# Projection stage of a Mamba-style block: per-channel constants of a group copied to one fixed place before its turns

## The chip, the cores and the metric

One core of a Trainium2 chip runs the whole program. The metric is device time in microseconds (us) from the first to the last instruction of one execution. Before the change it is 3418.48 us, the median of 3 runs (3416.52 to 3418.85). The profiled execution took 3417.97 us itself, and its trace spans 3416.0 us.

## What is computed

A layer in three parts, each added to its input: a cross attention of 64 sequences of 64 tokens against a context, a state-space mixer, and a token-wise mixing with a top-8 router. The change is in the mixer, which is, cut to what matters here:

```
proj = hidden @ in_proj_w.T                       # 512 -> gate (4096), hbc (6144), dt (64)
conv[t] = conv_bias + sum_k pad(hbc)[t+k] * conv_weight[:, k]     # 4 taps for each channel
xBC  = silu(conv)                                 # x (4096), B (8 x 128), C (8 x 128)
y    = scan(dt, A, B, C, x) + x * D               # D: one skip factor for each head
out  = (rmsnorm(y) * norm_weight * silu(gate)) @ out_proj_w.T
```

The per-channel constants of the mixer are 4 taps and a bias for each of the 6144 channels, and a skip factor for each head (64 channels).

## The kernel before, in words

**Order of the work.** Five engines have their own instruction lists, written out by hand, and meet at semaphores only. The program has an attention stage (its line numbers end near 690), a short stage for dt and the scan's factors, then the projection stage (tensors from line 695, engine code from 766 to 1125), and at the end the router stage. No planner orders anything: an engine takes its list in order and stops at a wait until that wait is met.

**The projection stage** has 8 groups (`g`) of channels. A group has 8 turns, one for each tile of 512 tokens, so there are 64 turns. Each engine has a loop over the groups and in it a loop of 4 rounds (`j`) with two turns written out: the first (`par` 0, called an even turn here) and the second (`par` 1, an odd turn). An address or a wait value that depends on `g` or `j` is worked out in registers of the engine's own sequencer. `it` counts the turns over all groups.

**TensorE (PE)** in a turn (`c_pe_turn`, L866): 64x64 matmuls of the scan's output for the turn before (`heads_out`, L801), ten projections of 12 matmuls each (`project`, L786) into banks 0 to 2 by turns, 16 matmuls of B by C (L837), transposes of the four x tiles (`turn_x`, L850), sums for the norm (L810, L816) and four products of 12 matmuls with the output weights (L826). `turn_x(it, 0)` comes after the seventh projection (`project(..., 6)`) and waits for `silu(2)` of the same turn.

**ScalarE (ACT)** in a turn (`c_act_turn`, L917), for each of the six channel tiles n (B, C and four of x): `tap(n)` (L926) multiplies a projection by the last tap, adds the bias and writes a buffer of three (`cv`); `silu(n)` (L931) turns the finished convolution into `bc` or `xs`. Beside these: gates (L939), skip terms `x * D` (`skip(t)`, L947), and the preparation of later weights (L259, L260, L267, L214, L215).

**VectorE (DVE)** in a turn (`c_dve_turn`, L1029): `conv(n)` (L1043) adds the other three taps, three instructions each, every one waiting for the one before it; in between lie the sums of y (L982), the gating (L988), scans (L1056), products (L1064, L1049) and the addition of the output (L1026). In order: `y_add(0)`, `conv(0)`, `y_add(1)`, `y_gate`, `scan(0)`, `conv(1)`, `scan(1)`, `scan(2)`, `conv(2)`, and so on.

So the chain from the first projection of a turn to `turn_x(it, 0)` is: L786, `tap(0)`, `conv(0)`, the DVE list down to `conv(2)`, `silu(2)`, L850.

**The constants** lie for all groups in three tensors: `cw` (taps, 24 words for each group and partition), `cb` (biases, 6 words), `dsk` (skip factors, 4 words). Every use in a turn takes its word at a place that depends on `g`:

```
act.activation(cv[:, n % 3, :], bank[PLACE[n] % 3][:, :], ACT.Identity, bias=cb[:, bass.ds(i, 1)],
               scale=cw[:, bass.ds(i, 1), 3])                       # tap(n), i = g * CT + n
dve.scalar_tensor_tensor(..., scalar=cw[:, bass.ds(i, 1), tap], ...)  # conv(n), three of them
act.activation(y[:, t, :], xs[:, t, :], ACT.Copy, scale=dsk[:, bass.ds(g * 4 + t, 1)])  # skip(t)
```

**At the beginning of a group** DVE waits for the taps' scaling by GpSimd (`w_tap`), then works out the scale of the next group's weights from a sum by PE (`dve_bound`, L224 to L245: seven very small instructions, most of them waiting for the one before), and GpSimd multiplies the next group's taps by it (`pool_taps`, L252). ACT waits for `w_tap` alone.

**At the start of the program** SyncE (SP) issues the loads one after the other: eye, `cw`, `cb`, `dsk` and the norm weights at L1423, with one semaphore (`more_in`) that DVE, ACT and GpSimd wait for.

Of the kernel before, what the change touches and what calls it, by code (L numbers as in the profile page):

```python
# [8 lines left out]
ALU = mybir.AluOpType  # L9
ACT = mybir.ActivationFunctionType  # L10
AX_X = mybir.AxisListType.X

P = 128
BATCH, SEQ, DM = 64, 64, 512
KT = DM // P
PAIRS = BATCH * SEQ // P
TILES = 8
# [4 lines left out]
H, HP, N_ST, G = 64, 64, 128, 8  # L22
HG = H // G
CT = 6
# [30 lines left out]

def build(nc, x, ctx_in, mask, w_all, w_dt, conv_w, conv_b, dt_bias, a_log, d_skip, norm_w,
          w_router, b_router, e_bias, ident_in, parity_in, eye_in, out, xt_d, da_d, w_d, wo_d):
# [4 lines left out]
    with ExitStack() as ctx:  # L62
        def sb(name, shape):
            return ctx.enter_context(nc.sbuf_tensor(name, shape, F32))
# [4 lines left out]
        def signal(name, per, credit=0):  # L69
            return Signal(sem(name), per, credit)  # L70

        bank = [ctx.enter_context(nc.psum_tensor(f"bank{i}", [P, 512], F32)) for i in range(8)]
# [5 lines left out]
        eye = sb("eye", [P, TOK])  # L78
        half_neg = sb("half_neg", [P, 4])
        dt_tok = sb("dt_tok", [P, PAIRS, H])  # L80
        cw = sb("cw", [P, (G + 1) * CT, 4])
        cb = sb("cb", [P, G * CT])
        dsk = sb("dsk", [P, G * 4])
        nw = sb("nw", [P, (G + 2) * 4])
        small = sb("small", [P, 64])
        wo_unscale = sb("wo_unscale", [P, G + 1])
        w_unscale = sb("w_unscale", [P, G + 1])
# [25 lines left out]
        more_in = sem("more_in")  # L113
        N_MORE = 16 * 5
        half_set = sem("half_set")
        v_zero = sem("v_zero")
        ones_set = sem("ones_set")
        stand = sem("stand")
# [61 lines left out]
        w_tap = signal("w_tap", 1)  # L180
# [6 lines left out]
        def one(v, n):  # L187
            return v[:, bass.ds(n, 1)]
# [58 lines left out]
        def pool_taps(pool, group):  # L247

            pool.wait_ge(w_sc.sem, w_sc.at(group, 4))
            pool.sem_inc(stand, 1)  # L250
            taps = cw[:, bass.ds(group * CT, CT), :]
            pool.tensor_tensor(taps, taps, one(w_unscale, group).unsqueeze(2).broadcast_to([P, CT, 4]), ALU.mult) \  # L252
                .then_inc(w_tap.sem, 1)
# [444 lines left out]
        xs = view(4, TOK)  # L698
        yn = halves(view(2, 4, TOK // 2))
        gs0 = view(4, TOK)  # L700
        cv = view(3, TOK)
        sq = view(TOK)
        assert used[0] >= b_end
        y = view(4, TOK)
# [46 lines left out]
        c_o = signal("c_o", 4)  # L751
        c_tap = signal("c_tap", CT)
        c_silu = signal("c_silu", CT)
        c_gate = signal("c_gate", GATES, GATES)
        c_sq = signal("c_sq", 1)
        c_ssum = signal("c_ssum", 2)
        c_xd = signal("c_xd", 4, 4)
# [12 lines left out]
        PLACE = {n: at for at, n in enumerate(ORDER)}  # L770
# [88 lines left out]
        def c_dve_group(dve, g):  # L859
            dve.wait_ge(w_tap.sem, w_tap.at(g, 1))  # L860
            dve_bound(dve, g + 1, bank[3][:, 256:256 + 2 * TILES])

        def c_act_group(act, g):
            act.wait_ge(w_tap.sem, w_tap.at(g, 1))

# [51 lines left out]
        def c_act_turn(act, g, j, par):  # L917
            it = g * TILES + j * 2 + par

            def tap(n):  # L920
                i = g * CT + n
                act.wait_ge(c_proj.sem, c_proj.at(it, PLACE[n] + 1))
                if n >= 3:
                    act.wait_ge(c_silu.sem, c_silu.at(it, n - 2))
                act.sem_inc(stand, 1)
                act.activation(cv[:, n % 3, :], bank[PLACE[n] % 3][:, :], ACT.Identity, bias=cb[:, bass.ds(i, 1)],  # L926
                               scale=cw[:, bass.ds(i, 1), 3]).then_inc(c_tap.sem, 1)

# [13 lines left out]
            def skip(t):  # L942
                act.wait_ge(c_silu.sem, c_silu.at(it, 3 + t))
                if t == 0:
                    act.wait_ge(c_ssum.sem, c_ssum.at(it, 2))
                act.sem_inc(stand, 1)
                act.activation(y[:, t, :], xs[:, t, :], ACT.Copy, scale=dsk[:, bass.ds(g * 4 + t, 1)]).then_inc(c_xd.sem, 1)  # L947

# [80 lines left out]
        def c_dve_turn(dve, g, j, par):  # L1029
# [3 lines left out]
            def conv(n):  # L1033
                i = g * CT + n
                h = bank[PLACE[n] % 3][:, :].rearrange("p (b t) -> p b t", t=SEQ)
                o = cv[:, n % 3, :].rearrange("p (b t) -> p b t", t=SEQ)
                for tap in range(3):
                    s = 3 - tap
                    if tap == 0:
                        dve.wait_ge(c_tap.sem, c_tap.at(it, n + 1))  # L1040
                    else:
                        dve.wait_ge(c_conv.sem, c_conv.at(it, 3 * n + tap))
                    dve.scalar_tensor_tensor(out=o[:, :, s:], in0=h[:, :, 0:SEQ - s], scalar=cw[:, bass.ds(i, 1), tap],  # L1043
                                             in1=o[:, :, s:], op0=ALU.mult, op1=ALU.add).then_inc(c_conv.sem, 1)
# [368 lines left out]
        def _(sp):  # L1413
# [6 lines left out]
            load_ctx(sp, 1, 1, first=True)  # L1420
            for dst, src in ((eye[:, :], eye_in), (cw[:, :, :], conv_w), (cb[:, :], conv_b), (dsk[:, :], d_skip),
                             (nw[:, :], norm_w)):
                sp.dma_start(dst, src).then_inc(more_in, 16)  # L1423
# [61 lines left out]
        def _(pool):  # L1485
# [37 lines left out]
            pool_residual(pool, PAIRS - 1, 1)  # L1523
            pool.wait_ge(more_in, N_MORE)
            pool_taps(pool, 0)
# [29 lines left out]
        def _(act):  # L1555
# [5 lines left out]
            act_norm(act, 1)  # L1561
            act.wait_ge(more_in, N_MORE)

# [295 lines left out]
```

## Time and profile before

| what | value |
|---|---|
| median of 3 runs | 3418.48 us (3416.52 to 3418.85) |
| profiled execution: own time / span of its trace | 3417.97 us / 3416.0 us |
| busy share over the span: PE, DVE, ACT, POOL | 94%, 80%, 57%, 27% |
| mean granted TensorE clock | 0.979 of full speed |
| projection stage, about | from 553 to 3270 us, 64 turns |

The busy share of an engine says how much of a stretch its instructions cover; PE's instructions overlap, and their ends are modelled.
### The profile page before, as it was taken

What the parts mean: (1) busy time and instruction counts of PE and PEld (TensorE: products, weight loads), DVE (VectorE), ACT (ScalarE), POOL (GpSimd) and SP (SyncE); (2) the same over time, 40 slices, a digit from 0 to 9 for tenths busy, and PEclk for the clock granted to TensorE, in tenths of its full rate; (3) what the DMA queues carried; (4) which work ended last, traced back from release to release, by engine and by line L of the source; (5) the groups of instructions that cost most, each with busy time, mean ns of one, the idle gap of its engine ahead of it and who ended that gap; (6) DMA issues with size and microseconds to landing.
All of it is one profiled execution on the core that took longest, in us unless ns stands there. A gap on an engine that the chain in (4) does not pass through costs nothing. (4 is left out here: it accounts for less than half of the span.)

```text
span 3416.0 us, 80018 instructions
## 1 busy us (share of the span) xinstructions
PE 3214.4 (94%) x27964; PEld 1747.9 (51%) x27964; DVE 2745.0 (80%) x4063; ACT 1931.4 (57%) x2938; POOL 926.1 (27%) x685
## 2 busy tenths in 40 slices
PE   7867878999999999999999999999999999999975
PEld 5655654555555555555555555555555555555543
DVE  8976997888888888888888888888888888888876
ACT  7877876555555555555555555555555555555545
POOL 7776841111111111111111111111111111211124
PEclk9988998999999999999999999999999999999988
DMA  2222125322332233224223422242223223322212
GB/s 79 60 62 74 32 93 157 95 84 83 112 94 81 81 116 90 81 81 124 81 81 81 124 81 81 81 124 81 81 82 124 81 81 87 118 81 81 69 34 86
DMA packets 141141, 299.48 MB, mean 88 GB/s; under 512 B 15009, under 2 KB 60705, under 8 KB 131873
## 3 DMA queue, kind: packets, MB, share of 16 engines
q1 hardware_dynamic: 138912, 290.44, 28.9%
q0 software_dynamic: 2176, 8.39, 0.7%
q8 instruction: 27, 0.44, 0.1%
q14 instruction: 26, 0.20, 0.0%
HBM read 247.93 MB, written 50.86 MB: 87 GB/s over the span
## 5 line engine op out<-in xcount | busy, mean ns | idle before, releaser
L786 PE MATMUL bank<-work 128*128 128x512 f16 x7680 | 1713.5, 380 | 0.0
L786 PEld LDWEIGHTS bank<-work 128*128 128x128 f16 x7680 | 736.6, 99 | 860.7 <-issue 2.7
L1043 DVE SCALAR_TENSOR_TENSOR work<-bank,cw,work 128x488 f32<-128x488 f32 (+2 forms) x1152 | 840.7, 730 | 207.4 <-ACT work L926 136.8
L826 PE MATMUL bank<-work 128*128 128x512 f16 x3120 | 707.9, 380 | 0.0
L931 ACT ACTIVATE work<-work 128x512 f32<-128x512 f32 x384 | 241.6, 629 | 736.3 <-DVE work L1043 735.7
L272 POOL TENSOR_TENSOR work<-work 128x896 f16<-128x896 f32 x72 | 165.2, 2294 | 1756.9 <-ACT work L267 1756.9
L926 ACT ACTIVATE work<-bank,cb,cw 128x512 f32<-128x512 f32 x384 | 297.2, 774 | 551.5 <-PE bank L786 551.5
L826 PEld LDWEIGHTS bank<-work 128*128 128x128 f16 x3120 | 305.9, 98 | 326.4 <-issue 3.6
L1056 DVE TENSOR_TENSOR_SCAN work<-work,eye 128x512 f32<-128x512 f32 x256 | 409.9, 1622 | 0.0
L1026 DVE SCALAR_TENSOR_TENSOR acc<-bank,work,acc 128x512 f32 x260 | 194.2, 747 | 221.0 <-PE bank L826 221.0
L405 POOL TENSOR_TENSOR work<-work,small 128x1024 f32<-128x1024 f32 x128 | 242.3, 1897 | 49.7 <-DVE small L394 49.6
L1049 DVE TENSOR_TENSOR work<-bank,dt_tok 128x512 f32<-128x512 f32 x256 | 174.1, 680 | 79.1 <-PE bank L850 79.1
L1104 POOL TENSOR_TENSOR work<-work 128x1024 f32<-128x1024 f32 x65 | 205.8, 3166 | 4.9 <-ACT work L908 2.6
L947 ACT ACTIVATE work<-work,dsk 128x512 f32<-128x512 f32 x256 | 182.5, 713 | 10.5 <-ACT work L931 6.6
L378 DVE SCALAR_TENSOR_TENSOR work<-bank,work 128x512 f32<-128x512 f32 x256 | 164.0, 682 | 27.6 <-PE bank L366 26.9
L982 DVE TENSOR_TENSOR work<-work,bank 128x512 f32<-128x512 f32 x260 | 166.3, 681 | 17.7 <-PE bank L801 16.0
L939 ACT ACTIVATE work<-bank,w_unscale 128x512 f32<-128x512 f32 x256 | 172.6, 674 | 1.6
L424 PE MATMUL bank<-ident,work 128*128 128x128 f32 x1024 | 153.2, 297 | 17.6 <-ACT work L411 9.5
L1064 DVE TENSOR_TENSOR work<-work,bank 128x512 f32<-128x512 f32 x256 | 167.3, 679 | 0.0
L1010 DVE SCALAR_TENSOR_TENSOR work<-work 128x1024 f16<-128x1024 f32 x130 | 163.5, 1299 | 1.5 <-ACT work L915 1.5
L850 PE MATMUL bank<-ident,work 128*128 128x128 f32 x1024 | 157.1, 276 | 6.5 <-ACT work L931 6.5
L801 PEld LDWEIGHTS bank<-work 64*64 64x64 f32 x8320 | 134.0, 135 | 51.6 <-issue 51.3
(147 smaller groups left out, 3376.2 us busy)
## 6 DMA issues: line engine op xcount, KB each, us to landing
work<-in_w_all SPq DMA_DIRECT2D x154, 448.0 KB, 4.3
work<-xt SPq DMA_DIRECT2D x64, 1024.0 KB, 4.8
work<-da SPq DMA_DIRECT2D x128, 512.0 KB, 7.0
w_split<-work SPq DMA_DIRECT2D x72, 320.0 KB, 7.1
work<-w_split SPq DMA_DIRECT2D x24, 512.0 KB, 4.2
wo_split<-work SPq DMA_DIRECT2D x72, 128.0 KB, 7.5
acc<-in_x SPq DMA_DIRECT2D x32, 256.0 KB, 3.4
work<-w_split SPq DMA_DIRECT2D x8, 1024.0 KB, 5.8
```

What stands on the lines that cost most here:

```text
L405: pool.tensor_tensor(heads, heads, low_of(half, part).unsqueeze(2).broadcast_to([P, 8, T_CTX]), ALU.subtract) \
L786: mm = pe.matmul(b[:, :], w_g[:, w_part, n, k, :], xT[:, par, x_part, k, :], start=s == 0, stop=s == len(steps) - 1)
L826: mm = pe.matmul(bank[6 + q % 2][:, :], yn[:, y_part, t, q * P:(q + 1) * P], w_o[:, w_part, t, :], start=s == 0, stop=s == len(steps) - 1)
L926: act.activation(cv[:, n % 3, :], bank[PLACE[n] % 3][:, :], ACT.Identity, bias=cb[:, bass.ds(i, 1)], scale=cw[:, bass.ds(i, 1), 3]).then_i ...
L931: act.activation(bc[:, n, :] if n < 2 else xs[:, n - 2, :], cv[:, n % 3, :], ACT.Silu) \
L939: act.activation(gs[par][:, n, :], bank[PLACE[CT + n] % 3][:, :], ACT.Silu, scale=one(w_unscale, g)).then_inc(c_gate.sem, 1)
L947: act.activation(y[:, t, :], xs[:, t, :], ACT.Copy, scale=dsk[:, bass.ds(g * 4 + t, 1)]).then_inc(c_xd.sem, 1)
L1026: dve.scalar_tensor_tensor(out=a, in0=bank[6 + q % 2][:, :], scalar=rs[:, q:q + 1], in1=a, op0=ALU.mult, op1=ALU.add).then_inc(c_acc.sem, 1)
L1043: dve.scalar_tensor_tensor(out=o[:, :, s:], in0=h[:, :, 0:SEQ - s], scalar=cw[:, bass.ds(i, 1), tap], in1=o[:, :, s:], op0=ALU.mult, op1=A ...
L1049: dve.tensor_tensor(dtx[:, :, t * P:(t + 1) * P].rearrange("p q (h c) -> p q h c", c=HP), bank[4 + t % 2][:, :].rearrange("p (q h c) -> p ...
L1056: dve.tensor_tensor_scan(mm_sb[:, q, :], da[:, q, :], eye[:, :], 0.0, ALU.mult, ALU.add) \
L1104: pool.tensor_tensor(y[:, 0:2, :], y[:, 0:2, :], y[:, 2:4, :], ALU.add).then_inc(c_ssum.sem, 1)
```

## The change

The three tensors become one, `con`, of 34 words for each group (24 taps, 6 biases, 4 skip factors) and with a padded ninth group; it is loaded by one DMA in place of three. At the beginning of a group, before `dve_bound`, DVE waits until the last skip term of the turn before is done, and copies the group's 34 words into a buffer `now`. DVE then waits for its own copy, and ACT waits for the copy where it waited for `w_tap`. All uses in the turns read `now` at addresses that are fixed when the program is built.

```diff
-        cw = sb("cw", [P, (G + 1) * CT, 4])
-        cb = sb("cb", [P, G * CT])
-        dsk = sb("dsk", [P, G * 4])
+        con = sb("con", [P, G + 1, CT * 4 + CT + 4])
+        now = sb("now", [P, CT * 4 + CT + 4])
...
-        N_MORE = 16 * 5
+        N_MORE = 16 * 3
...
-            taps = cw[:, bass.ds(group * CT, CT), :]
-            pool.tensor_tensor(taps, taps, one(w_unscale, group).unsqueeze(2).broadcast_to([P, CT, 4]), ALU.mult) \
+            taps = con[:, bass.ds(group, 1), 0:CT * 4]
+            pool.tensor_tensor(taps, taps, one(w_unscale, group).unsqueeze(2).broadcast_to([P, 1, CT * 4]), ALU.mult) \
                 .then_inc(w_tap.sem, 1)
...
+        c_now = signal("c_now", 1)
...
         def c_dve_group(dve, g):
             dve.wait_ge(w_tap.sem, w_tap.at(g, 1))
+            dve.sem_inc(stand, 1)
+            dve.wait_ge(c_xd.sem, c_xd.at(g * TILES - 1, 4))
+            dve.tensor_copy(now[:, :], con[:, bass.ds(g, 1), :].rearrange("p o n -> p (o n)")).then_inc(c_now.sem, 1)
+            dve.wait_ge(c_now.sem, c_now.at(g, 1))
+            dve.sem_inc(stand, 1)
             dve_bound(dve, g + 1, bank[3][:, 256:256 + 2 * TILES])
 
         def c_act_group(act, g):
-            act.wait_ge(w_tap.sem, w_tap.at(g, 1))
+            act.wait_ge(c_now.sem, c_now.at(g, 1))
+            act.sem_inc(stand, 1)
...
             def tap(n):
-                i = g * CT + n
...
-                act.activation(cv[:, n % 3, :], bank[PLACE[n] % 3][:, :], ACT.Identity, bias=cb[:, bass.ds(i, 1)],
-                               scale=cw[:, bass.ds(i, 1), 3]).then_inc(c_tap.sem, 1)
+                act.activation(cv[:, n % 3, :], bank[PLACE[n] % 3][:, :], ACT.Identity, bias=now[:, CT * 4 + n:CT * 4 + n + 1],
+                               scale=now[:, 4 * n + 3:4 * n + 4]).then_inc(c_tap.sem, 1)
...
-                act.activation(y[:, t, :], xs[:, t, :], ACT.Copy, scale=dsk[:, bass.ds(g * 4 + t, 1)]).then_inc(c_xd.sem, 1)
+                act.activation(y[:, t, :], xs[:, t, :], ACT.Copy, scale=now[:, CT * 5 + t:CT * 5 + t + 1]).then_inc(c_xd.sem, 1)
...
             def conv(n):
-                i = g * CT + n
...
-                    dve.scalar_tensor_tensor(out=o[:, :, s:], in0=h[:, :, 0:SEQ - s], scalar=cw[:, bass.ds(i, 1), tap],
+                    dve.scalar_tensor_tensor(out=o[:, :, s:], in0=h[:, :, 0:SEQ - s], scalar=now[:, 4 * n + tap:4 * n + tap + 1],
                                              in1=o[:, :, s:], op0=ALU.mult, op1=ALU.add).then_inc(c_conv.sem, 1)
...
-            for dst, src in ((eye[:, :], eye_in), (cw[:, :, :], conv_w), (cb[:, :], conv_b), (dsk[:, :], d_skip),
-                             (nw[:, :], norm_w)):
+            for dst, src in ((eye[:, :], eye_in), (con[:, :, :], per_group), (nw[:, :], norm_w)):
                 sp.dma_start(dst, src).then_inc(more_in, 16)
```

On the host the three arrays are laid side by side for each group; nothing else is changed there.

## Rows read from the trace of the kernel before

**Rows 1.** Stretch of the projection stage: span, busy us (count) by engine, clock.

```profile
560.00:3270.00 2710.00, 2703.54 (x21543) 1395.33 (x21534) 2192.65 (x2990) 1414.22 (x2048) 509.19 (x280) 1.00 0.31 91
```

**Rows 2.** Timeline of PE, one odd and one even turn (start, length).

```profile
937.74 1.16 PE L801 MATMUL bank<-work 64*64 64x64 f32 x64
...
953.20 0.69 PE L837 MATMUL bank<-work 128*64 128x64 f32 x16
...
959.00 0.60 PE L850 MATMUL bank<-ident,work 128*128 128x128 f32 x4
...
979.78 1.16 PE L801 MATMUL bank<-work 64*64 64x64 f32 x64
...
995.29 0.69 PE L837 MATMUL bank<-work 128*64 128x64 f32 x16
...
1001.47 0.65 PE L850 MATMUL bank<-ident,work 128*128 128x128 f32 x4 [0.20 <-ACT work L931]
...
1022.53 0.68 PE L801 MATMUL bank<-work 64*64 64x64 f32 x30
```

**Rows 3.** Who waited for ScalarE's silu (L931): us in total, times.

```profile
  PE bank L850: 6.5, 32
```

**Rows 4.** Timeline of ACT: first tap and silu(2) of the same two turns.

```profile
941.73 0.78 ACT L926 ACTIVATE work<-bank,cb,cw 128x512 f32<-128x512 f32 x1 [6.02 <-PE bank L786]
...
957.74 0.63 ACT L931 ACTIVATE work<-work 128x512 f32<-128x512 f32 x1 [2.54 <-DVE work L1043]
...
983.89 0.78 ACT L926 ACTIVATE work<-bank,cb,cw 128x512 f32<-128x512 f32 x1 [6.51 <-PE bank L786]
...
1000.71 0.63 ACT L931 ACTIVATE work<-work 128x512 f32<-128x512 f32 x1 [3.19 <-DVE work L1043]
```

**Rows 5.** Timeline of DVE: conv(0) of the same two turns.

```profile
942.54 2.27 DVE L1043 SCALAR_TENSOR_TENSOR work<-bank,cw,work 128x488 f32<-128x488 f32 x3 [2.21 <-ACT work L926]
...
984.83 0.72 DVE L1043 SCALAR_TENSOR_TENSOR work<-bank,cw,work 128x488 f32<-128x488 f32 x1 [2.42 <-ACT work L926]
985.72 0.73 DVE L1043 SCALAR_TENSOR_TENSOR work<-bank,cw,work 128x496 f32<-128x496 f32 x1 [0.16 <-DVE work L1043]
```

**Rows 6.** Register work of L1043 and L926: even turn, whole run (ns min/median/max, first start).

```profile
L1043 DVEq FUSED_REGOPS  x18: 57/60/81, 984.7 to 1016.9; - x18
...
L926 ACTq FUSED_REGOPS  x6: 74/79/79, 983.7 to 1013.9; - x6
...
L1043 DVEq FUSED_REGOPS  x576: 57/60/81, 560.5 to 3222.5; - x192
```

**Rows 7.** Timeline at the beginning of the second group: ACT, PE, DVE.

```profile
890.51 0.72 ACT L947 ACTIVATE work<-work,dsk 128x512 f32<-128x512 f32 x1
...
894.96 1.16 PE L801 MATMUL bank<-work 64*64 64x64 f32 x64
...
896.11 0.17 DVE L230 TENSOR_REDUCE work<-bank 128x2 f32<-128x16 f32 x1 [0.23 <-issue]
896.44 0.17 DVE L233 TENSOR_SCALAR work<-work 128x2 uint32<-128x2 uint32 x1 [0.15 <-DVE work L230]
...
898.18 1.28 DVE L982 TENSOR_TENSOR work<-work,bank 128x512 f32<-128x512 f32 x2 [0.22 <-issue]
900.02 0.73 DVE L1043 SCALAR_TENSOR_TENSOR work<-bank,cw,work 128x488 f32<-128x488 f32 x1 [0.56 <-ACT work L926]
```

**Rows 8.** Groups by line and form (count, busy us, mean ns).

```profile
L1043 DVE SCALAR_TENSOR_TENSOR work<-bank,cw,work 128x504 f32<-128x504 f32 x384 | 285.3, 743 | 35.0 <-DVE work L1043 4.9
...
L1026 DVE SCALAR_TENSOR_TENSOR acc<-bank,work,acc 128x512 f32 x256 | 191.2, 747 | 208.4 <-PE bank L826 208.4
```

**Rows 9.** Groups by line: TensorE's projections and output products (count, busy us, mean ns).

```profile
L786 PE MATMUL bank<-work 128*128 128x512 f16 x7680 | 1713.5, 380 | 0.0
...
L826 PE MATMUL bank<-work 128*128 128x512 f16 x3120 | 707.9, 380 | 0.0
```

**Rows 10.** Timeline of ACT at the program's start: its first softmax.

```profile
18.84 1.06 ACT L411 ACTIVATE work<-work 128x1024 f32<-128x1024 f32 x1 [7.68 <-POOL work L405]
```

More of the change, by code:

```diff
@@ L53, in at, with build @@
         return turn * self.per + (n + self.credit)
-def build(nc, x, ctx_in, mask, w_all, w_dt, conv_w, conv_b, dt_bias, a_log, d_skip, norm_w,
+def build(nc, x, ctx_in, mask, w_all, w_dt, per_group, dt_bias, a_log, norm_w,
           w_router, b_router, e_bias, ident_in, parity_in, eye_in, out, xt_d, da_d, w_d, wo_d):
@@ L1835 @@
         "w_dt": k_major(w[-H:][None])[0],
-        "conv_w": np.pad(channel_tiles(a["L0_attn_conv_weight"]), ((0, 0), (0, CT), (0, 0))),
-        "conv_b": channel_tiles(a["L0_attn_conv_bias"][:, None])[:, :, 0],
+        "per_group": np.pad(np.concatenate([
+            channel_tiles(a["L0_attn_conv_weight"]).reshape(P, G, CT * 4),
+            channel_tiles(a["L0_attn_conv_bias"][:, None]).reshape(P, G, CT),
+            np.repeat(a["L0_attn_D"], HP).reshape(G, 4, P).transpose(2, 0, 1)], 2), ((0, 0), (0, 1), (0, 0))),
         "dt_bias": a["L0_attn_dt_bias"][:, None], "a_log": a["L0_attn_A_log"][:, None],
-        "d_skip": np.repeat(a["L0_attn_D"], HP).reshape(G * 4, P).T,
         "norm_w": np.pad(a["L0_attn_norm_weight"].reshape(G * 4, P).T, ((0, 0), (0, 8))),
```

## The prediction

> **What bounds the kernel now.** I read the projection stage first: its 64 turns are most of the span, and the change touches nothing else but one load and an allocation. The busy shares of the stage's stretch say that TensorE works in 2703.5 of 2710.0 us at full granted clock [rows 1]. Read alone, that row says there is nothing to gain beyond 6.5 us, whatever happens on DVE and ACT.
>
> The timeline of PE says something else, and it is the view to trust here, since it holds starts and not modelled ends. The odd turn shown takes 979.78 - 937.74 = 42.04 us, the even one behind it 1022.53 - 979.78 = 42.75 us [rows 2]; the other turns repeat this pair (the last odd turn of a group is a little longer for the sum that PE forms there, the very first turn is longer for other reasons). Both turns hold the same matmuls. The even one is 0.71 us longer, 32 times: 22.7 us. The Trainium skill, Perfetto Trace Analysis, opening note, calls matmul busy time a bad metric because matmuls are pipelined; by busy time the loss would be 6.5 us, by starts 22.7.
>
> Where is it lost? Counted from the turn's own start, the transposes of x tile 0 (L850) begin at 21.26 in the odd and 21.69 in the even turn; in the even one PE stands idle until silu(2) (L931) ends [rows 2], and the list of who waited for L931 has exactly 32 such waits of TensorE in the whole run [rows 3]. silu(2) ends at 957.74 + 0.63 - 937.74 = 20.63 in the odd turn and at 1000.71 + 0.63 - 979.78 = 21.56 in the even one [rows 2, 4]; from its end to the transposes 0.13 us pass. So the odd turn has a reserve of 21.26 - 20.63 - 0.13 = 0.50 us, and the even turn is over its limit.
>
> Why is silu(2) 0.93 us later in even turns? tap(0) starts at 3.99 in the odd and 4.11 in the even turn: 0.12 later [rows 2, 4]. conv(0) starts at 4.80 against 5.05: another 0.13 [rows 2, 5]. Its three instructions follow without a visible gap in the odd turn, with 0.16 us in the even one [rows 5]. The even turn has 18 register computations at L1043 and 6 at L926; over the run L1043 has 576, which is 32 turns by 18, so odd turns have none: the addresses worked out in the first turn of a round are used again in the second [rows 6]. They do not run ahead: the first of L1043 starts at 984.7, when tap(0) has just ended (983.89 + 0.78 = 984.67) and DVE had long been idle [rows 4 to 6]. Each puts about 0.12 us between a wait that is met and the instruction behind it. On the chain to silu(2) there is one such step on ACT and seven on DVE (nine, less the first of conv(1) and of conv(2), which I take as covered by the DVE work ahead of them): 8 x 0.12 = 0.96, near the 0.93 measured.
>
> **The change part by part.** *Fixed addresses in the turns.* The register work at L1043, L926 and L947 goes. The even chain then has the odd one's times, silu(2) is due at about 20.63, and the stop of TensorE is gone; since only 0.38 of the 0.93 us must go for that (the 0.43 by which the transposes are late, less 0.05 that lies ahead of them), this does not hang on the last of the steps. What stays: the 16 matmuls L837 begin 15.46 after the odd and 15.51 after the even turn's start [rows 2], before any of this, for a reason on PE's own queue that the change leaves: 0.05. Of the 0.71, 0.38 is the stop itself and 0.28 comes behind it. That part is the open term: if it follows from the stop (the transposes after it take 0.65 instead of 0.60 [rows 2], and later tiles inherit the lateness of DVE), all of it goes; if it has its own cause, none. I take all, because even and odd turns differ in nothing else that I find. Gain: 0.66 x 32 = 21.1 us; bounds 0.38 x 32 = 12.2 and 0.71 x 32 = 22.7.
>
> *Time of the instructions themselves.* Reading a word at a fixed instead of a computed place: a DVE instruction of the same kind that already reads a fixed place takes 747 ns for 512 elements, L1043 743 for 504 [rows 8]. I take nothing either way.
>
> *Copy and wait at the beginning of a group.* The trace has no such copy. Nearest rows: two very small DVE instructions, the second waiting for the first, start 896.44 - 896.11 = 0.33 us apart [rows 7]. Low end one such step, 0.33; high end two, 0.66, for the two added waits and the address of the group. I take 0.5. Behind it on DVE's list stand dve_bound and y_add(0), which ends at 898.18 + 1.28 = 899.46; conv(0) then waited 0.56 for tap(0), until 900.02 [rows 7]. Without register work conv(0) could start 0.25 earlier, at 899.77, so 0.31 of that idle time is left to hide the copy. conv(0) comes 0.02 to 0.35 late, inside silu(2)'s reserve of 0.50: cost nothing. Were the cover gone, each 0.1 us costs 0.8 us over eight groups. The other waits: the last skip term ends at 890.51 + 0.72 = 891.23, almost 5 us before DVE comes to it; ACT, which now waits for the copy with tap(0) queued behind it, has it by about 896.11 + 0.66 = 896.77; tap(0), which starts 984.83 - 983.89 = 0.94 ahead of conv(0), cannot start before 900.02 - 0.94 - 0.12 = 898.96 for its projection [rows 4, 5, 7]. PE waits for the first step of dve_bound only ahead of L837, 15 us into the turn [rows 2]; GpSimd's taps are for the next group, 8 turns on.
>
> *Loads.* Two DMA issues fewer on SP move the loads behind them forward by under 1 us. ACT's first softmax waits 7.68 us for GpSimd, not for a load [rows 10]: nothing.
>
> **The sum.** -21.1 us. The profiled execution took 3417.97 us, 0.5 below the median of the runs; against the median, 3418.48 - 21.1 = 3397.4 us. With TensorE without a stop in either kind of turn, nothing on ACT or DVE is late next; the limit is then the matmuls.
>
> **Rivals.** *Only part of it goes.* The 0.28 us behind the stop have a cause of their own, or the copy eats the reserve. Gain 12.2 us, 3406.3; by the idle time that the busy row shows, 6.5 us, 3412. For it: the modelled idle time is only 0.20 us a turn [rows 2]. Against it: the turns' starts are not modelled.
>
> *The register work costs nothing, or does not go.* Then even turns stay 42.75 and the copy is hidden: 3418.5. The Trainium skill, Perfetto Trace Analysis, section DVE / Act Engine Instruction, says that the sequencer pushes an instruction into a wait queue and is then ready for the next; by that rule register work for the next instruction would run while one waits, and the change would gain nothing. The trace speaks against it: the register work itself begins only when the awaited instruction has ended [rows 4, 6]. Left for it: wait values still depend on the turn, and the compiled program could put their computation into the same places.
>
> *Slower: every tile behind the buffers moves.* The constants take 340 words where they took 296, so the large work area starts at another address. Place: the 12 x 14 = 168 large matmuls of a turn, 10,752 in the stage. Price: 10.8 us for each ns by which one gets slower. From (21.1 + 6.8) / 10.8 = 2.6 ns it outweighs the gain by more than a measurement can miss; at 5 ns the time is 3418.5 - 21.1 + 53.8 = 3451. For it: no row varies an address. Against it: two kinds of these matmuls, with different tiles at different places, both take 380 ns [rows 9].
>
> **How the numbers follow.** Forecast 0.75, partial gain 0.11, nothing 0.08, slower 0.06. About 0.2% (6.8 us) can be told from no change. Faster by more: the forecast and nearly all of the partial case, 0.85; within: 0.09; slower: 0.06. The range runs from the full 22.7 us and some scatter of the runs (3394.5) to the lower bound of the open term, 3406.3, rounded to 3407: it leaves out the cases of nothing and slower and some of the partial one.
>
> **What would show it.** Right: even turns of 42.09 us and odd ones of 42.04; no wait of L850 for L931; no FUSED_REGOPS at the lines of tap and conv; silu(2) 20.6 after the start of an even turn; the first turn of a group not longer than the other even ones by more than 0.1. Wrong: FUSED_REGOPS still between conv's instructions (nothing goes); even turns near 42.37 (the 0.28 stays); a first turn with a new stop at L850 (the copy); odd turns longer than 42.04 (addresses).

## The result, and the profile after

The changed kernel takes 3392.49 us (median of 4 runs, 3391.81 to 3393.65) beside 3417.50 us for the kernel before (4 runs, 3416.26 to 3418.85): a ratio of 0.9927, 95% interval 0.9916 to 0.9939. The same program was run again in a later comparison: 3393.55 us (5 runs, 3392.67 to 3397.36), ratio 0.9934 [0.9921, 0.9948]. The forecast was 3397.4 us, and the low end of its range, 3394.5, lies above both medians: the direction and the mechanism came out, the gain was larger than the range allowed.

The profiled execution of the changed kernel took 3393.65 us with a span of 3391.5; before it was 3417.97 and 3416.0, so 24.5 us of span have gone. Lines of the stage have moved: L801 is now L802, L786 L787, L826 L827, L837 L838, L850 L851, L926 L932, L931 L937, L1043 L1048; the copy is L864.

First the timeline of PE in an odd turn and the even one behind it (start in us, length, engine, line, operation), the answer to [rows 2]:

```profile
933.18 1.16 PE L802 MATMUL bank<-work 64*64 64x64 f32 x64
...
948.64 0.69 PE L838 MATMUL bank<-work 128*64 128x64 f32 x16
954.45 0.60 PE L851 MATMUL bank<-ident,work 128*128 128x128 f32 x4
...
975.23 1.16 PE L802 MATMUL bank<-work 64*64 64x64 f32 x64
...
990.69 0.69 PE L838 MATMUL bank<-work 128*64 128x64 f32 x16
996.50 0.60 PE L851 MATMUL bank<-ident,work 128*128 128x128 f32 x4
...
1017.28 1.16 PE L802 MATMUL bank<-work 64*64 64x64 f32 x64
```

The odd turn takes 975.23 - 933.18 = 42.05 us, the even one 1017.28 - 975.23 = 42.05. The pair of 42.04 and 42.75 has become two equal turns. The transposes begin 21.27 us after the start of either, and L838 15.46 after the start of either: the 0.05 that the prediction left to the even turn has gone too.

The timelines of ACT and DVE in the same two turns, with first tap, silu(2) and conv(0) ([rows 4, 5]; idle time before, and what ended it, in brackets):

```profile
937.16 0.78 ACT L932 ACTIVATE work<-bank,now 128x512 f32<-128x512 f32 x1 [6.31 <-PE bank L787]
...
953.17 0.63 ACT L937 ACTIVATE work<-work 128x512 f32<-128x512 f32 x1 [2.52 <-DVE work L1048]
...
979.22 0.78 ACT L932 ACTIVATE work<-bank,now 128x512 f32<-128x512 f32 x1 [6.38 <-PE bank L787]
...
995.22 0.63 ACT L937 ACTIVATE work<-work 128x512 f32<-128x512 f32 x1 [2.51 <-DVE work L1048]
```

```profile
937.98 2.27 DVE L1048 SCALAR_TENSOR_TENSOR work<-bank,now,work 128x488 f32<-128x488 f32 x3 [2.19 <-ACT work L932]
...
980.03 2.27 DVE L1048 SCALAR_TENSOR_TENSOR work<-bank,now,work 128x488 f32<-128x488 f32 x3 [2.16 <-ACT work L932]
```

Tap(0) starts 3.98 and 3.99 us into the turn, conv(0) 4.80 in both and as one run of three; silu(2) ends at 953.17 + 0.63 - 933.18 = 20.62 in the odd and 995.22 + 0.63 - 975.23 = 20.62 in the even turn, where it was 21.56.

Everything recorded for line L1048, and who waited for L937, over the whole run ([rows 3, 6]):

```profile
L1048 DVE SCALAR_TENSOR_TENSOR work<-bank,now,work x1152: 693/734/745, 559.4 to 3241.1; 128x488 f32<-128x488 f32 x192
```

```profile
L937 ACT ACTIVATE work<-work x384: 616/632/638, 561.7 to 3241.9; 128x512 f32<-128x512 f32 x192
...
who waited for it (us, times):
busy tenths in 40 slices 0000000000000000000000000000000000000000
```

There is no line of FUSED_REGOPS under L1048 any more, and under "who waited for it" nothing stands before the next view begins: the 32 waits of TensorE are gone.

The stretch of the stage and the first turn (columns as in [rows 1]: span, busy us and count of PE, PEld, DVE, ACT, POOL, then the granted clock):

```profile
560.00:3247.00 2687.00, 2687.00 (x21505) 1398.26 (x21502) 2192.83 (x2997) 1418.43 (x2047) 486.25 (x280) 1.00 0.31 91
552.84:596.61 43.77, 43.77 (x340) 22.86 (x339) 34.51 (x52) 22.79 (x33) 7.63 (x5) 0.96 0.32 93
```

PE's busy time in the stage fell from 2703.54 to 2687.00 us with the same matmuls, by 16.5 us. Of these, 1.2 belong to the granted clock of the very first turn (second line, needed below); some 15 us of what was shown as busy had been waiting.

**Where the 24.5 us came from**, in the profiled pair, by starts of L801 and L802: 24 even turns inside the groups by 42.751 - 42.050 = 0.70 make 16.8; the first turn of the seven later groups, 42.773 - 42.114 = 0.66, makes 4.6; the very first turn went from 45.66 to 43.76, 1.9; what lies behind the stage, code that the change does not touch, from 145.8 to 144.5, 1.3; what lies ahead of it is 0.1 longer. Odd turns are unchanged.

### The profile page after: what moved, and what is told of

It reads as the page before. It is cut to its first block and busy times, and to the rows that moved or that the text cites. A ratio compares the mean times of both kernels' runs of the same rounds, so it can differ in the third digit from the quotient of the medians.

```text
span 3391.5 us, 79168 instructions
## 1 busy us (share of the span) xinstructions
PE 3200.3 (94%) x27964; PEld 1752.5 (52%) x27964; DVE 2744.2 (81%) x4071; ACT 1936.9 (57%) x2938; POOL 903.1 (27%) x685
## 5 line engine op out<-in xcount | busy, mean ns | idle before, releaser
L787 PE MATMUL bank<-work 128*128 128x512 f16 x7680 | 1712.4, 379 | 0.0
L787 PEld LDWEIGHTS bank<-work 128*128 128x128 f16 x7680 | 736.3, 98 | 859.8 <-issue 1.2
L1048 DVE SCALAR_TENSOR_TENSOR work<-bank,now,work 128x488 f32<-128x488 f32 (+2 forms) x1152 | 841.0, 730 | 152.2 <-ACT work L932 124.9
L827 PE MATMUL bank<-work 128*128 128x512 f16 x3120 | 706.7, 379 | 0.0
L932 ACT ACTIVATE work<-bank,now 128x512 f32<-128x512 f32 x384 | 297.9, 776 | 602.3 <-PE bank L787 602.3
L937 ACT ACTIVATE work<-work 128x512 f32<-128x512 f32 x384 | 241.7, 629 | 654.8 <-DVE work L1048 654.8
L272 POOL TENSOR_TENSOR work<-work 128x896 f16<-128x896 f32 x72 | 147.4, 2047 | 1753.1 <-ACT work L267 1753.1
L827 PEld LDWEIGHTS bank<-work 128*128 128x128 f16 x3120 | 305.7, 98 | 325.7 <-issue 2.5
L953 ACT ACTIVATE work<-work,now 128x512 f32<-128x512 f32 x256 | 182.7, 714 | 7.6
L424 PE MATMUL bank<-ident,work 128*128 128x128 f32 x1024 | 154.6, 299 | 17.9 <-ACT work L411 10.0
L802 PEld LDWEIGHTS bank<-work 64*64 64x64 f32 x8320 | 134.0, 135 | 51.6 <-issue 51.3
L394 DVE TENSOR_REDUCE small<-work 128x8 f32<-128x1024 f32 x128 | 156.2, 1220 | 4.4
```

The lines of the kernel that those rows point to most:

```text
L787: mm = pe.matmul(b[:, :], w_g[:, w_part, n, k, :], xT[:, par, x_part, k, :], start=s == 0, stop=s == len(steps) - 1)
L827: mm = pe.matmul(bank[6 + q % 2][:, :], yn[:, y_part, t, q * P:(q + 1) * P], w_o[:, w_part, t, :], start=s == 0, stop=s == len(steps) - 1)
L937: act.activation(bc[:, n, :] if n < 2 else xs[:, n - 2, :], cv[:, n % 3, :], ACT.Silu) \
L953: act.activation(y[:, t, :], xs[:, t, :], ACT.Copy, scale=now[:, CT * 5 + t:CT * 5 + t + 1]).then_inc(c_xd.sem, 1)
```

## The experiments

The theory: register steps of the even turns delay the chain tap, conv, silu(2), which ends in a stop of TensorE, and the lateness is then handed on. Rivals: the moved buffers, the shorter load or the copy's rearranged start of a group bring the time (then the register steps are free); the even turn is longer for itself; the 0.28 us behind the stop have their own cause.

Turn lengths are medians over the turns of a kind, from the starts of L801 or its successor; times are medians.

```
                    even    first of   odd       us    n  ratio to before, 95%
                             a group
before             42.751   42.773   42.048   
after              42.050   42.114   42.047   3392.49  4  0.9927 [0.9916, 0.9939]
after, again       42.053   42.126   42.047   3393.55  5  0.9934 [0.9921, 0.9948]
copy, old uses     42.693   42.744   42.048   3415.96 10  0.9995 [0.9985, 1.0004]
kinds swapped      42.053   42.112   42.702   3415.95 10  0.9996 [0.9986, 1.0006]
ACT's uses fixed   42.507   42.746   42.048   3410.68 10  0.9980 [0.9970, 0.9989]
DVE's uses fixed   42.063   42.118   42.047   3393.96  4  0.9926 [0.9910, 0.9943]
conv(1) fixed      42.479   42.533   42.048   3408.72  9  0.9974 [0.9964, 0.9983]
tiles 0-2 fixed    42.053   42.115   42.047   3396.35  5  0.9936 [0.9922, 0.9950]
before, moved      42.757   42.778   42.049   3417.56 11  1.0000 [0.9991, 1.0009]
no copy            42.050   42.052   42.047   3395.32  5  0.9933 [0.9920, 0.9947]
copy twice         42.052   42.441   42.047   3397.47  4  0.9943 [0.9928, 0.9958]
copy on ACT        42.053   42.053   42.047   3394.39  5  0.9931 [0.9918, 0.9945]
```

The runs of one kernel spread over up to 6.6 us (3391.76 to 3398.38 with tiles 0 to 2 fixed), so differences of 1 or 2 us are read from the turns and not from the totals. Four totals did miss what was expected of them: the changed kernel run again, 3393.55, where 3394 to 3396 was expected; and, counted from that, tiles 0 to 2 fixed 2.8 above it (1.5 at most expected), no copy 1.8 above it (0.5 below expected) and two copies 3.9 above it (1.5 to 3.5 expected).

**Copy and load as changed, but all uses at computed addresses.** From the changed kernel:

```diff
-  bias=now[:, CT * 4 + n:CT * 4 + n + 1], scale=now[:, 4 * n + 3:4 * n + 4]
+  bias=con[:, bass.ds(g, 1), CT * 4 + n], scale=con[:, bass.ds(g, 1), 4 * n + 3]
-  scale=now[:, CT * 5 + t:CT * 5 + t + 1]
+  scale=con[:, bass.ds(g, 1), CT * 5 + t]
-  scalar=now[:, 4 * n + tap:4 * n + tap + 1]
+  scalar=con[:, bass.ds(g, 1), 4 * n + tap]
```

> The changed kernel with its one load, the copy and both waits, but all uses in the turns again read the tensor of all groups at places worked out from the group (17 register computations an even turn on DVE, one less than before, since the first word shares the address of the copy). Theory (register steps on the chain to silu(2) make TensorE stop): even turns 42.6 to 42.75 us, odd ones 42.05, the 32 waits of L851 for silu are there, total 3412 to 3418 us. Rival (the gain came from the load, the moved addresses or the copy itself): total near 3392 us, even turns 42.05.

It stays at 3415.96 us. The timeline of PE in an even turn of it:

```profile
979.45 1.16 PE L802 MATMUL bank<-work 64*64 64x64 f32 x64
...
1001.08 0.65 PE L851 MATMUL bank<-ident,work 128*128 128x128 f32 x4 [0.17 <-ACT work L937]
1001.57 1.02 PE L817 MATMUL bank<-work 128*128 128x1 f32 x8
...
1013.35 0.66 PE L851 MATMUL bank<-ident,work 128*128 128x128 f32 x4
...
1022.15 1.16 PE L802 MATMUL bank<-work 64*64 64x64 f32 x64
```

The stop is there again: the transposes begin at 21.63, and the turn takes 42.70. So the gain is in the way of addressing; load, layout and copy bring nothing. (The two rows in between are read further below.)

**Fixed addresses in even turns, computed ones in odd turns.**

```diff
-  scalar=now[:, 4 * n + tap:4 * n + tap + 1]
+  scalar=now[:, 4 * n + tap:4 * n + tap + 1] if par == 0 else con[:, bass.ds(g, 1), 4 * n + tap]
...
```

(and the same for bias and the two scales of ACT.)

> Even turns (the first of a round) read the copy at fixed places, odd turns read the tensor of all groups at computed places, so that the register work now lies in the odd turns. Theory: the turns change places, odd turns 42.6 to 42.75 us and even ones 42.05, with the waits of L851 for silu in the odd ones; total 3412 to 3418 us. Rival (even turns are longer for a reason of their own, which the change took away by the way): odd turns stay 42.05, total 3392 to 3396 us.

The timeline of PE in an odd and the even turn behind it, and the register work recorded for L1048:

```profile
935.22 1.16 PE L802 MATMUL bank<-work 64*64 64x64 f32 x64
...
956.85 0.65 PE L851 MATMUL bank<-ident,work 128*128 128x128 f32 x4 [0.20 <-ACT work L937]
...
977.92 1.16 PE L802 MATMUL bank<-work 64*64 64x64 f32 x64
...
1020.00 1.16 PE L802 MATMUL bank<-work 64*64 64x64 f32 x64
```

```profile
L1048 DVEq FUSED_REGOPS  x544: 57/57/71, 601.8 to 3262.0; - x182
```

Now the odd turn has the stop (956.85 - 935.22 = 21.63) and takes 42.70, and the even one 42.08 (median of its kind 42.05); the register work begins in the second turn of the run. The loss goes where the register work goes: the even turn has no length of its own. The total is before's again.

**One engine's uses fixed, the other's computed.** With the two ways of addressing above, first ACT's uses fixed and conv's computed, then the other way round.

```diff
   (ACT's uses fixed)
-  scalar=now[:, 4 * n + tap:4 * n + tap + 1]
+  scalar=con[:, bass.ds(g, 1), 4 * n + tap]
```

> Only ScalarE's uses (last tap, bias, skip factor) are at fixed places; DVE's taps are computed. Theory: one step of 0.12 us of eight goes from the chain, and one more on DVE that shares the copy's address; even turns 42.4 to 42.6 us, total 3407 to 3414 us. Rival (ScalarE's part alone carries the gain): 3392 to 3395 us.

> Only DVE's taps are at fixed places; ScalarE's uses are computed. Theory: seven of eight steps go, silu(2) is only 0.12 us later than in odd turns, which lies inside its reserve of 0.5 us; even turns 42.05 to 42.1 us, total 3391 to 3395 us, like the whole change. Rival (every step counts on the time, no reserve): even turns 42.15 to 42.2, total 3396 to 3398 us.

With ACT's uses fixed the transposes of an even turn begin at 999.57 - 978.13 = 21.44. Of the 0.64 us by which the even turn with all uses computed is too long (42.693 against 42.050), ACT's steps take 0.19 away, and DVE's alone 0.63, to 42.063. The 0.19 is not one step of the kernel before: with all uses computed from `con`, ACT has a second register instruction ahead of tap(0) (32 of ALU_OP at L932 beside the 192 of FUSED_REGOPS; the kernel before has the 192 alone), and tap(0) starts 4.18 into the turn instead of 4.11. The parts are not additive, because the reserve absorbs a small lateness: ACT's steps alone stay inside it, DVE's alone do not. In the first turn of a group fixed uses on ACT change nothing (42.746 against 42.744): there conv(0) waits for DVE's own list, not for tap(0).

**Only conv(1) fixed.**

```diff
-  scalar=con[:, bass.ds(g, 1), 4 * n + tap]
+  scalar=now[:, 4 * n + tap:4 * n + tap + 1] if n == 1 else con[:, bass.ds(g, 1), 4 * n + tap]
```

> Only the three taps of DVE's conv(1) are at fixed places, all other uses are computed; baseline is the run with the copy alone (even turns 42.69 us). Theory (steps of 0.12 us add up along the chain, the first of conv(1) being covered): two visible steps go, 0.24 us; even turns 42.4 to 42.5 us, 6 to 9 us less than the copy alone. Rival (conv(1) is not on the chain, since the scans before and behind it set DVE's pace): even turns 42.69, no change.

An even turn is 42.479, 0.21 less than with all uses computed. By the prediction's count two of conv(1)'s three steps are visible, 2 x 0.12 = 0.24: the price of a step holds to within 0.02. Three steps off, part of the loss off.

**Fixed for tiles 0 to 2 only** (the chain up to silu(2)); tiles 3 to 5 and the skip terms computed.

```diff
-  scalar=now[:, 4 * n + tap:4 * n + tap + 1]
+  scalar=now[:, 4 * n + tap:4 * n + tap + 1] if n <= 2 else con[:, bass.ds(g, 1), 4 * n + tap]
...
```

> Taps and biases of tiles 0 to 2 at fixed places on ScalarE and DVE, those of tiles 3 to 5 and the skip factors computed. Theory (all of an even turn's loss comes from the chain to silu(2), what lies behind the stop follows from it): even turns 42.05 to 42.1 us, total like the changed kernel within 1.5 us. Rival (the 0.28 us behind the stop have their own cause in the later tiles): even turns 42.3 us or more, total some 8 us above the changed kernel.

The register work that is left at L1048:

```profile
L1048 DVEq FUSED_REGOPS  x288: 57/57/71, 578.9 to 3200.8; - x144
```

Half of it, 9 steps an even turn, is still done, and an even turn takes 42.053. So register steps behind silu(2) cost nothing as long as the chain ahead is on time, and the 0.28 us behind the stop has no cause that stands without the stop. How it follows from it shows in kernels with stops of different size: us by which the four sets of transposes and the end of an even turn are late against the changed kernel's 21.27, 27.70, 33.31, 38.93 and 42.05 (for the copy done twice, below, of a group's first turn).

```
                    tile 0   1     2     3    end
all uses computed    0.36  0.48  0.59  0.65  0.65
ACT's uses fixed     0.17  0.29  0.40  0.45  0.45
conv(1) fixed        0.15  0.26  0.38  0.43  0.43
copy twice           0.05  0.40  0.40  0.40  0.40
```

In the first three the part behind the stop is 0.28 or 0.29, whatever the size of the stop. The rows of the kernel with all uses computed, shown above, say where it arises. The transposes of tile 0 take 0.65 us where they take 0.60 on time. The norm sums behind them (L817) take 1.02 where 0.95 is usual, because their weight loads follow a sum of GpSimd that is late as well (shown below for the copies). At tile 2 there is a second stop, of 0.11: the transposes begin at 1013.35, 0.05 after silu(4) ends (1012.67 + 0.63 on ACT's timeline), and take 0.66. Behind that nothing is added. In the last kernel of the table, whose turns hold no register steps, there is no stop at tile 2.

Silu(4) ends 33.85 us into the turn with all uses computed, 32.52 in the changed kernel and 32.99 with tiles 0 to 2 fixed, and tile 2 is due at 33.31. So the register steps of conv(3) and conv(4) alone stay inside the reserve there, and the second stop seems to need them and the lateness handed on together. That pairing was not tried by itself.

**The kernel before, with its later buffers moved.**

```diff
+        pad = sb("pad", [P, 56])
```

> The kernel before with 56 unused words behind the skip factors, so that all tensors behind them, the work area among them, lie at the addresses of the changed kernel; nothing else differs. Theory: same time, 3416 to 3418.5 us, even turns 42.75. Rival (the moved addresses bring part of the gain, 2 to 3 us): 3413 to 3415 us.

3417.56 us, ratio 1.0000 [0.9991, 1.0009], turns as before. The rival of the moved addresses, the only slower one, falls.

**No copy; the copy twice; the copy on ACT.**

```diff
   (no copy)
-        now = sb("now", [P, CT * 4 + CT + 4])
+        now = con[:, 0, :]
+        pad = sb("pad", [P, CT * 4 + CT + 4])
...
-            dve.wait_ge(c_xd.sem, c_xd.at(g * TILES - 1, 4))
-            dve.tensor_copy(now[:, :], con[:, bass.ds(g, 1), :].rearrange("p o n -> p (o n)")).then_inc(c_now.sem, 1)
-            dve.wait_ge(c_now.sem, c_now.at(g, 1))
...
   (copy twice)
+            dve.tensor_copy(now[:, :], con[:, bass.ds(g, 1), :].rearrange("p o n -> p (o n)")).then_inc(c_now.sem, 1)
+            dve.wait_ge(c_now.sem, c_now.at(g, 2))
...
   (copy on ACT, ahead of its first turn; DVE's copy and waits go)
+            act.wait_ge(w_tap.sem, w_tap.at(g, 1))
+            act.wait_ge(c_xd.sem, c_xd.at(g * TILES - 1, 4))
+            act.activation(now[:, :], con[:, bass.ds(g, 1), :].rearrange("p o n -> p (o n)"), ACT.Copy).then_inc(c_now.sem, 1)
             act.wait_ge(c_now.sem, c_now.at(g, 1))
```

> The changed kernel without the copy and its waits: all groups read the first group's words at their fixed place, so seven groups are computed with wrong taps, biases and skip factors. It prices the copy. Theory: first turns of groups 42.05 instead of 42.11 us, total 0.5 us less than the changed kernel. Rival (the copy costs more than its turn shows): over 1.5 us less.

> The changed kernel with the copy made twice, the second after the first; DVE and ScalarE wait for the second. The one copy set DVE back by 0.64 us at a group's beginning and conv(0) by 0.24. Theory (reserve of 0.5 us, then TensorE stops): conv(0) 0.7 to 0.9 us late, first turns of a group 42.3 to 42.6 us with a wait of L851 for silu, total 1.5 to 3.5 us above the changed kernel. Rival (DVE has more slack there): first turns 42.11 as with one copy.

> The changed kernel with the copy made by ScalarE, which waits over 6 us for the first projection of a group; DVE has no copy and no wait. Theory: first turns of a group 42.05 instead of 42.11 us, total 0.5 us less, which the runs cannot tell from the changed kernel (3393 to 3396 us). Rival (ScalarE's copy makes the first tap late): first turns longer than 42.11.

The beginning of the second group in the changed kernel, all engines, in order of time ([rows 7] before):

```profile
891.07 1.16 PE L802 MATMUL bank<-work 64*64 64x64 f32 x64
...
892.23 0.18 DVE L864 COPY now<-con 128x34 f32 x1 [0.24 <-issue]
892.87 0.18 DVE L230 TENSOR_REDUCE work<-bank 128x2 f32<-128x16 f32 x1 [0.46 <-DVE now L864]
...
896.11 2.27 DVE L1048 SCALAR_TENSOR_TENSOR work<-bank,now,work 128x488 f32<-128x488 f32 x3
...
905.11 3.99 DVE L1061 TENSOR_TENSOR_SCAN work<-work,eye 128x512 f32<-128x512 f32 x2
905.74 2.28 POOL L272 TENSOR_TENSOR work<-work 128x896 f16<-128x896 f32 x1 [11.13 <-ACT work L267]
...
911.33 1.28 POOL L1111 TENSOR_TENSOR work<-work 128x512 f32<-128x512 f32 x1
...
912.74 0.97 PEld L817 LDWEIGHTS bank<-work 128*128 128x128 f32 x8
912.78 1.01 PE L817 MATMUL bank<-work 128*128 128x1 f32 x8
```

And the same place with the copy done twice:

```profile
890.12 1.16 PE L802 MATMUL bank<-work 64*64 64x64 f32 x64
...
891.27 0.18 DVE L864 COPY now<-con 128x34 f32 x1 [0.24 <-issue]
891.61 0.18 DVE L867 COPY now<-con 128x34 f32 x1 [0.15 <-DVE now L864]
892.25 0.17 DVE L230 TENSOR_REDUCE work<-bank 128x2 f32<-128x16 f32 x1 [0.46 <-DVE now L867]
...
904.49 3.99 DVE L1064 TENSOR_TENSOR_SCAN work<-work,eye 128x512 f32<-128x512 f32 x2
904.99 2.41 POOL L272 TENSOR_TENSOR work<-work 128x896 f16<-128x896 f32 x1 [11.01 <-ACT work L267]
...
910.72 1.28 POOL L1114 TENSOR_TENSOR work<-work 128x512 f32<-128x512 f32 x1
911.44 0.65 PE L851 MATMUL bank<-ident,work 128*128 128x128 f32 x4
...
912.13 1.05 PE L817 MATMUL bank<-work 128*128 128x1 f32 x8
```

Without the copy seven groups are computed with the constants of the first, so that run only prices the copy. The copy pushes DVE's list by 892.87 - 892.23 = 0.64 us, and conv(0) starts 896.11 - 891.07 = 5.04 into the turn where 4.80 is usual: 0.24 late. The first turn is then 42.114 where it is 42.052 without a copy: 0.06, over seven groups 0.4 us. The second copy adds 0.34 and turns a nearly hidden cost into one that shows: 42.441, 0.33 a group, nearly all of what was added. Conv(0) comes 0.57 late then (895.49 - 890.12 = 5.37 into the turn), not the 0.7 to 0.9 expected.

Where it shows is not where it was expected. With two copies the transposes L851 are at 911.44 - 890.12 = 21.32, only 0.05 late; the norm sums L817 come at 22.01 instead of 21.71, 0.30 late. They wait for the last sum of GpSimd, L1114, which ends at 910.72 + 1.28 = 912.00, 0.13 ahead of them. With one copy it ends at 912.61, and the weight loads of L817 (PEld) begin 0.13 behind that, at 912.74. So what is late next is GpSimd's sum.

The same turn with the copy on ACT:

```profile
892.33 1.16 PE L802 MATMUL bank<-work 64*64 64x64 f32 x64
...
906.13 3.99 DVE L1060 TENSOR_TENSOR_SCAN work<-work,eye 128x512 f32<-128x512 f32 x2
907.00 2.04 POOL L272 TENSOR_TENSOR work<-work 128x896 f16<-128x896 f32 x1 [11.78 <-ACT work L267]
...
912.35 1.28 POOL L1110 TENSOR_TENSOR work<-work 128x512 f32<-128x512 f32 x1
...
913.93 0.97 PEld L817 LDWEIGHTS bank<-work 128*128 128x128 f32 x8
914.04 0.95 PE L817 MATMUL bank<-work 128*128 128x1 f32 x8
...
934.38 1.16 PE L802 MATMUL bank<-work 64*64 64x64 f32 x64
```

934.38 - 892.33 = 42.05, like every other turn. GpSimd's sum ends at 912.35 + 1.28 - 892.33 = 21.30 here, 21.54 with one copy and 21.88 with two, and the eight matmuls L817 take 0.95, 1.01 and 1.05. Their weight loads begin at 913.93 - 892.33 = 21.60 here, 0.30 behind the sum, and at 912.74 - 891.07 = 21.67 with one copy. By its turns this is the best version, by 0.4 us in all; its runs, 3394.39 us [3392.31 to 3397.12], don't tell it from the changed kernel.

## Why the prediction was right or wrong

**The view.** Trusting the starts of the turns over PE's busy row was right: that row allowed 6.5 us, the starts 22.7, and the turns gave 16.8 + 4.6 + 0.7 = 22.1 (the 0.7 for the first turn is taken from the other even turns). The Trainium skill, Perfetto Trace Analysis, opening note, warns that busy time of matmuls misleads because they are pipelined; here it hid some 15 us of waiting.

**Step (the 0.71 comes from register steps on the chain): right.** Swapping moved the loss to the other turns; fixing conv(1) took off 0.21 of a foreseen 0.24; and silu(2) ends at 20.62 where 20.63 was forecast. ACT's part came out at 0.19 where one step of 0.12 was counted, but in a kernel with one register instruction more on ACT, as said above. The rival that register work runs ahead, 3418.5 us, rested beside the Trainium skill's rule (Perfetto Trace Analysis, section DVE / Act Engine Instruction) that the sequencer pushes an instruction into a wait queue and is ready for the next. For this register work the measurement decides against that reading: it began after the wait, and taking it away brought 0.7%. Register work for a wait's own value does run ahead: in the even turn shown of the kernel before, that of L1042, the wait of conv's second and third instruction, is recorded at 984.9 and 985.7, under the instructions that begin at 984.83 and 985.72 [rows 5]. What is paid here is the address work that stands behind a wait.

**Step (0.28 behind the stop): right as a sum.** All of it went, and the kernel with tiles 0 to 2 fixed shows that it was handed down. Not foreseen: with a stop of 0.15 it was as large as with 0.36, and part of it is a second stop at tile 2.

**Step (L837, 0.05, "a reason on PE's own queue that the change leaves"): wrong.** This is the step of the sum that failed: the term was kept at 0.05 x 32 = 1.6 us, and it went. It was the same chain one tile earlier, for L837 waits for silu(1). The timeline of that even turn of the kernel before, ACT, DVE and GpSimd (the rows of the last two are used in the last section):

```profile
994.31 3.98 DVE L1056 TENSOR_TENSOR_SCAN work<-work,eye 128x512 f32<-128x512 f32 x2
994.42 0.63 ACT L931 ACTIVATE work<-work 128x512 f32<-128x512 f32 x1
994.58 2.62 POOL L272 TENSOR_TENSOR work<-work 128x896 f16<-128x896 f32 x1 [32.60 <-ACT work L267]
...
1000.52 1.28 POOL L1106 TENSOR_TENSOR work<-work 128x512 f32<-128x512 f32 x1
```

Silu(1) ends at 995.05, and L837 began at 995.29 [rows 2]. In the changed kernel silu(1) comes earlier with the rest, and L838 begins at 15.46 in both turns. The other kernels bear this out (medians over turns of a kind): where silu(1) ends 15.27 to 15.30 into the turn, L837 or its successor begins 0.23 or 0.24 behind it, at 15.50 to 15.54; where it ends at 15.21 or earlier, at 15.46 or 15.47.

**Step (the copy costs nothing): nearly right, by too short a list.** DVE was pushed by 0.64, at the high end of 0.33 to 0.66 and above the 0.5 taken; conv(0) came 0.24 late, inside the 0.02 to 0.35 foreseen. It cost 0.06 a group because the reserve of 0.50 was counted for silu(2) and L850 alone. GpSimd's sum has less: it ends at 21.30 in a turn on time, the weight loads of L817 follow it by 0.13 at the least and are due at 21.60, so 0.17 are left. One copy makes the sum 0.24 late, 0.07 more than that, and 0.06 show. A new stop was expected at L850; it came, with the second copy, at the norm sums.

**Steps at nothing:** instruction times (L1048's three forms 743, 734 and 713 ns), the loads, the moved buffers: the runs with the copy alone and with moved buffers confirm them.

**The total.** 21.1 us were predicted. By the working of these steps it becomes 21.1 + 1.6 - 0.4 = 22.3, beside the 22.1 of the turns. The other 2.4 of the 24.5 us in the profiled pair lie in the first turn (1.9 - 0.7 = 1.2) and behind the stage (1.3), less 0.1 ahead of it, and there the granted clock differs. At the start of the stage both kernels have it at 0.50, the lower of its two levels (1.2 GHz), from 553 to 556 us, and at 1.00 (2.4 GHz) from 559 us on; between 556 and 559 us it is 0.54 in the kernel before and 0.90 in the changed one. In the four kernels compared here, the lower the mean granted clock of that first turn, the longer it is: 0.93 and 45.66 us in the kernel before (0.7 of it the stop), 0.94 and 44.67 in the changed kernel run again, 0.96 and 43.77 in the changed kernel above, 0.97 and 43.25 with the copy on ACT. The same program shows 43.77 and 44.67, and the kernel before with moved buffers 44.48. So where the clock rises shifts a run by about a microsecond without any change of the program.

The thirteen profiled executions together speak for scatter and not for a further gain. The very first turn takes 44.80 us on average in the five kernels whose first turn has the stop, in full or in part, and 44.04 in the eight where it has none: 0.76 apart, about the stop itself. What lies behind the stage takes 145.5 in the five and 145.8 in the eight. And the 28 runs of the five programs without a stop and with at most one copy (the changed kernel twice, no copy, copy on ACT, DVE's uses fixed, tiles 0 to 2 fixed) average 3394.4 us, 22.8 under the 3417.2 of the 54 runs of the kernel before. So the turns' 22.1 are nearly the whole gain, and the 25.0 of the first comparison (3417.50 - 3392.49) were in part luck.

The time lies below the range, then, for the missed 1.6 us and for a range that held too little scatter. The low end of the range, 3394.5, allowed "some scatter" of 1.3 us below the whole loss of the turns, and that was too little: the base alone lay 1.3 us lower in the later comparisons (54 runs of the kernel before, median 3417.2, against 3418.48 of three), so that with the corrected gain the forecast would have been 3417.2 - 22.3 = 3394.9; and the two medians of the changed kernel lay 0.9 and 1.9 us under the mean of the 28.

## What to carry to other kernels

Compare turns of one kind by their starts before believing a busy share, and if one of two unrolled turns is longer, look in it for register work that computes an address between a wait and its instruction: here a tenth of a microsecond each, multiplied by a dependent chain. Only the steps ahead of the point where the bound engine waits are worth removing, and a copy of the constants pays if it stands where there is reserve; count that reserve against every engine that hands the lateness on, not only against the first one found. When the forecast is a sum of small terms, let the range hold the scatter of the base and of the stretches where the clock changes, which here was as large as the terms argued about.

## What was not expected of the hardware

GpSimd's instruction L272, always the same shape, took 2.62 us in even turns of the kernel before, 2.07 in its odd ones and 2.04 in the turns of the changed kernel; 2.28 in the first turn of a group, 2.41 there with two copies. It has no computed address of the changed kind and waits for ACT, not for DVE. Yet where it starts hardly matters for its end. From the start of DVE's pair of scans to the end of L272, by the rows shown: 997.20 - 994.31 = 2.89 (before, even turn), 908.02 - 905.11 = 2.91 (one copy), 907.40 - 904.49 = 2.91 (two), 909.04 - 906.13 = 2.91 (copy on ACT). To the end of GpSimd's last sum it is 7.49, 7.50, 7.51 and 7.50. GpSimd follows DVE's list here, though none of these instructions waits directly for one of DVE's: L272 waits for ACT's L267, and the larger sum behind it for ACT's square.

What the scans take belongs to it (everything recorded for their line in the changed kernel; ns min/median/max):

```profile
L1061 DVE TENSOR_TENSOR_SCAN work<-work,eye x256: 1203/1216/2859, 565.1 to 3226.2; 128x512 f32<-128x512 f32 x128
```

A scan takes 1.21 us alone and up to 2.86. Of the pair at 905.11 one is short, so the other takes most of the 3.99: by these rows the two engines hold each other up, GpSimd until the first scan is over and DVE's second scan until L272 is. The Trainium skill, SBUF — State Buffer, section Who interferes with whom, says that a DVE instruction with two SBUF inputs contends with a GpSimd instruction that reads SBUF. The rows agree: both inputs of the scan lie there, and the end of L272 stays 2.89 to 2.91 behind the first scan's start in all four kernels, although its own start moves from 0.27 to 0.87 behind it. No run took the scans or L272 away, so the cause is read from the rows and not shown by an experiment. If it holds, a late DVE made GpSimd's sum late with no wait in between, and the reserve has to be counted for it as well.
